# Four reorderings of instructions in an attention and ternary feed-forward kernel: the folding of the V bias, a V product, X tile 1's statistics and the squares of the extra keys

**Trace summary.** The page is one execution under the profiler, slowest core; times in us unless marked ns, Lnnn a source line. Parts: engine busy times, 40 slices in busy tenths (PEclk is TensorE's granted clock), DMA queues, the critical chain, the costliest instruction groups (busy, mean ns, idle before and its releaser), DMA issues.

```text
span 187.1 us, 3899 instructions; the slowest of 8 cores (180.0 to 187.1 us)
## 1 busy us (share of the span) xinstructions
PE 171.7 (92%) x1356; PEld 119.4 (64%) x1356; DVE 163.6 (87%) x357; ACT 154.9 (83%) x342; POOL 75.7 (40%) x54
## 2 busy tenths in 40 slices
PE   7697778799995999999999999999999999999990
PEld 7556546456671667776667675777566867666650
DVE  1789899999999769998999899987899999999942
ACT  3255338999994769999999999999999999878880
POOL 7012337799697140974747199003201002011110
PEclk9999999999998599999999999999999999999998
DMA  6899998400303117500000024540000000000033
GB/s 151 228 321 252 338 267 304 173 9 8 80 3 107 55 24 277 159 17 0 2 0 4 4 87 168 213 154 7 0 2 0 4 4 0 0 0 0 0 93 88
DMA packets 8404, 16.84 MB, mean 90 GB/s; under 512 B 2774, under 2 KB 3798, under 8 KB 8384
## 3 DMA queue, kind: packets, MB, share of 16 engines
q1 hardware_dynamic: 8380, 16.58, 29.1%
q10 hardware_dynamic: 4, 0.00, 0.0%
HBM read 15.63 MB, written 0.82 MB: 88 GB/s over the span
## 4 chain that ended last, share of the span: by engine, by line
PE 58%; DVE 14%; ACT 9%; issue 7%; POOL 5%; DMA 3%; ACTq 1%; SPq 0%
PE Z L511 12%; PE Z L690 10%; PE Z L642 7%; PE Z L635 7%; PE Z L580 4%; PE Z L714 4%; PE Z L653 4%; ACT Pb L1249 4%; DMA Yf<-yT 3%; ACT W L1128 3%; POOL kr L407 2%; POOL dr L407 2%; PE Z L704 2%; DVE kvar L1713 2%; PE Z L606 2%
## 5 line engine op out<-in xcount | busy, mean ns | idle before, releaser
L1249 ACT ACTIVATE Pb<-Z,nmax 100x345 f32<-100x345 f32 x64 | 34.8, 558 | 2.9 <-DVE nmax L1731 2.6
L407 POOL TENSOR_TENSOR kr<-kvar,half 128x16 f32<-128x16 f32 (+1 forms) x9 | 29.1, 3236 | 17.3 <-DVE kvar L1715 17.0
L1731 DVE TENSOR_REDUCE nmax<-Z 100x2 f32<-100x690 f32 x32 | 27.6, 864 | 0.0
L642 PEld LDWEIGHTS Z<-ident,Pb 100*128 100x128 f32 (+1 forms) x192 | 19.0, 147 | 7.9 <-issue 3.8
L642 PE MATMUL Z<-ident,Pb 100*128 100x100 f32 (+1 forms) x192 | 23.2, 254 | 0.2
L1263 ACT ACTIVATE PTs<-Z 128x400 f32<-128x400 f32 (+1 forms) x48 | 23.0, 515 | 0.1
L690 PE MATMUL Z<-W,XQT 128*100 128x512 fp8e4 (+1 forms) x96 | 21.7, 361 | 0.1
L635 PE MATMUL Z<-KT,QT 32*100 32x361 f32 x128 | 19.3, 511 | 2.2 <-DVE XNTlow L1673 2.1
L1128 ACT ACTIVATE W<-RAW,wscale 128x1408 int8<-128x1408 f32 x12 | 17.9, 1504 | 0.0
L1120 ACT ACTIVATE W<-RAW 128x1408 fp8e4<-128x1408 f32 x12 | 16.6, 1385 | 0.0
L690 PEld LDWEIGHTS Z<-W,XQT 128*100 128x100 bf16 x96 | 11.2, 124 | 6.2 <-issue 1.5
(11 more groups left out here) (201 smaller groups left out, 458.3 us busy)
## 6 DMA issues: line engine op xcount, KB each, us to landing
RAW<-w1r SPq DMA_DIRECT2D x4, 704.0 KB, 16.0
RAW<-w2r SPq DMA_DIRECT2D x4, 704.0 KB, 4.6
RAW<-w3r SPq DMA_DIRECT2D x4, 704.0 KB, 4.2
Yf<-yT SPq DMA_DIRECT2D x4, 361.0 KB, 7.6
wqf<-wq SPq DMA_DIRECT2D x2, 512.0 KB, 8.5
wof<-wo SPq DMA_DIRECT2D x1, 1024.0 KB, 11.5
XC<-x SPq DMA_DIRECT2D x4, 200.0 KB
out<-OUT SPq DMA_DIRECT2D x4, 200.0 KB
```

The lines of the kernel that those rows point to most:

```text
L407: pool.tensor_tensor(dst, src, half[0:rows, 0:n], ALU.pow).then_inc(ready, 1)
L642: mm = pe.transpose(S[k][0:ROWS[c], j * S1:j * S1 + S1], Pb[0:S1, g % 2, j, c * P:c * P + ROWS[c]], ident[0:S1, 0:S1])
L1249: act.activation(Pb[0:S1, g % 2, j, :], S[k][0:S1, 0:MAIN], ACT.Exp, bias=nmax[b % 2][:, h:h + 1], accum_out=rsum[b % 2][:, h:h + 1]).then ...
L1731: dve.tensor_reduce(nmax[b % 2][:, h:h + 2], Z[0:S1, k:k + 2, 0:MAIN], X, ALU.max, negate=True).then_inc(s_max, 1)
```

**Starting point.**

- time, median of three runs: 188.0 us (187.96 to 202.07)
- time of the profiled execution: 188.91 us
- its span, core 0 (the slowest): 187.1 us, mean granted clock 0.978
- cores 1, 2, 3, 4: 186.1, 186.1, 185.8, 186.1 us, clock 0.985, 0.985, 0.991, 0.991
- cores 5, 6, 7: 182.9, 180.0, 182.1 us, clock 1.000, 1.000, 0.995

**Task.**

```python
# x: (32, 100, 512), ctx: (32, 361, 256); the last 16 rows of ctx are a second set of keys ("dca")
xn = layernorm(x)
q = ln(xn @ Wq + bq) * qn_w + qn_b              # per head, 16 heads of 32
k = ln(ctx[:, :345] @ Wk + bk) * kn_w + kn_b    # per head
v = ctx[:, :345] @ Wv + bv
k_dca = ln(ctx[:, 345:] @ Wkd + bkd) * kn_dca_w + kn_dca_b
v_dca = ctx[:, 345:] @ Wvd + bvd
c = softmax(q k^T / sqrt(32)) v + softmax(q k_dca^T / sqrt(32)) v_dca
x = x + c @ Wo + bo

t = quant8(rmsnorm(layernorm(x)))               # rows rounded to 8 bits
h = silu(t @ ternary(w1)) * (t @ ternary(w2))   # 512 -> 1408
x = x + quant8(rmsnorm(h)) @ ternary(w3)        # 1408 -> 512
```

**Patch.** Four steps move within their engines' lists; no instruction is added, dropped or resized.

- VectorE: `fold_bv(2)` moves from before `low_x(2, 1)` to just before `fold_bv(3)`.
- VectorE: `stats_x(1)`, which reads X tile 1, moves from before `centre_q(0)` to after `norm_k(0, 1)`, and `norm_k(0, 0)` now stands ahead of `centre_q(0)`.
- ScalarE: `square_dca(3)` moves from after the first two V copies to before `high_y(1)`.
- TensorE: `project_k(1, 0, 5)` changes places with `project_v(0, 2, 6)`, so that this V product and `turn_k(0, 0, 2)` come first.

```diff
--- before.py
+++ after.py
@@ -735,10 +735,10 @@
             project_v(0, 0, 7)
             pe.wait_ge(dk_step, 2)
             project_v(0, 1, 4)
-            project_k(1, 0, 5)
+            project_v(0, 2, 6)
             pe.wait_ge(k_biased, 3)
             turn_k(0, 0, 2)
-            project_v(0, 2, 6)
+            project_k(1, 0, 5)
             pe.wait_ge(q_biased, 1)
             project_k(1, 1, 1)
             turn_k(0, 1, 0)
@@ -1326,10 +1326,10 @@
             high_w(Wv, wvf, slice(0, KC), wv_loaded, 16, wv_high)
             square_k(0, 2)
             root_k()
+            square_dca(3)
             high_y(1)
             copy_v(0, 0, 7)
             copy_v(0, 1, 4)
-            square_dca(3)
             square_q(0)
             affine_k(0, 0, 2)
             high_w(Wo, wof, slice(0, QC), wo_loaded, 16, wo_high)
@@ -1922,11 +1922,11 @@
             var_k(0, 2)
             refine_k()
             bias_q(0, 1)
-            stats_x(1)
+            norm_k(0, 0)
             centre_q(0)
-            norm_k(0, 0)
             var_dca()
             norm_k(0, 1)
+            stats_x(1)
             var_q(0)
             bias_k(1, 0, 5)
             moments_x(1)
@@ -1964,13 +1964,13 @@
             threshold(0, 4)
             high_y(3)
             bias_k(2, 0, 5)
-            fold_bv(2)
             low_x(2, 1)
             bias_k(2, 1, 0)
             row_max(0, 2, 1, 6)
             norm_k(1, 2)
             norm_q(1)
             row_max(0, 3, 0, 3)
+            fold_bv(2)
             fold_bv(3)
             var_k(2, 0)
             bias_q(2, 5)
```

**Predicted.** TensorE was taken to bound the kernel from 59 us on. Core 0: 187.1 - 5.5 - 2.0 = 179.6, core 5 179.5; 7.5 us off the slowest, 7.0 kept: 188.0 - 7.0 = 181.0 us, range 178.8 to 184.6.

**Outcome.** New time over old: 0.9776, so faster.

| | before | after |
|---|---|---|
| time, median of six runs | 188.19 us | 184.04 us |
| ratio, 95% interval | | 0.9776 (0.976 to 0.9792) |
| profiled execution | 188.91 us | 183.89 us |
| its span, slowest core | 187.1 us (core 0) | 182.1 us (core 7) |
| spans of all cores | 180.0 to 187.1 us | 179.9 to 182.1 us |

The time fell by 4.15 us, 2.2%. The forecast was 181.0 us, a gain of 7.0 us, in a range of 178.8 to 184.6: the direction and the range held, the size of the gain was too large by about 3 us. The fastest core did not move (180.0 and 179.9 us); cores 0 to 4, the late ones before, came down from 185.8 to 187.1 us to 181.4 to 181.9. One of the six runs before (202.07 us) and two after (200.48 and 200.68, with four cores at a granted clock near 0.85) fell into a slower state, and the ratio is taken without them.

What follows compares the result with a forecast made beforehand.

Steps and rivals of the forecast that it cites:

- the fold link is worth 5.5 us on core 0: Third bias-fold link on VectorE, ahead of X tile 2's low part: unheld after its move, core 0 gains about 5.5 us.
- The clock's part of that step: Q product behind the link on core 0: without TensorE's idling, twelve matmuls save up to 12 x 0.24 = 2.9 us.
- The wait's part: Low part of X tile 2, waiting behind the held link on core 0: comes 3.1 us earlier, near 55.9.
- core 5 gains 1.4 us from it: Same link on core 5, held only 2.62 us with the clock at full: moving it gains about 1.4 us.
- the opening brings 2.0 us: Moves in the opening, with earlier inverse root and first K turn: 2.0 us for both cores, less where weight transfers are late.
- the Newton step: In the opening: takes 1.64 us, usually 0.2; should escape GpSimd's subtraction because the high part of Y comes late enough.
- The inverse root of the extra keys: In the opening: early squares and the later read of X tile 1 let it begin near 27.2 instead of 29.40.
- another VectorE step under a subtraction: Strongest counter-case: shifted lists cause this on GpSimd, TensorE idles, and the lower clock with it costs 5 to 9 us: 188.5 us.
- a core that is late there ends late: TensorE's chain of waits from 59 to 104 us: lateness there lasts to the end; core 0 ends 4.2 us after core 5.
- ScalarE, which was expected to absorb a part after 104 us: ScalarE, nearly full after 104 us, may absorb part of the gain; so 7.0 us was kept of 7.5.

**Why the direction was right and the size was not.**

**The main cause.** The kernel is faster since the third link of the bias fold, a VectorE instruction, no longer stands where a GpSimd subtraction holds it up ahead of work that TensorE waits for. Moving that link, and nothing else, brought 188.53 to 184.75 us. The three moves in the opening alone measured 188.0 us, ratio 0.9983 with 1 inside the interval. In the kernel before, the link took 3.96 to 3.98 us on five of the eight cores instead of 0.73, the low part of X tile 2 waited behind it, TensorE idled 2.15 us, and its granted clock fell to the lower of its two levels, 1.2 of 2.4 GHz, for some us. The stretches 55 to 61 and 61 to 67 us of the slowest core, before and then after (columns: us, busy time and instructions of PE, PEld, DVE, ACT and POOL, granted clock, share and rate of the DMA engines):

```profile
55.00:61.00 6.00, 3.85 (x18) 1.67 (x16) 6.00 (x7) 3.41 (x7) 4.47 (x3) 0.87 0.34 98
61.00:67.00 6.00, 6.00 (x30) 4.05 (x32) 3.62 (x9) 3.74 (x10) 2.35 (x1) 0.56 0.12 31
```

```profile
55.00:61.00 6.00, 6.00 (x53) 3.87 (x55) 5.45 (x10) 6.00 (x13) 4.06 (x3) 1.00 0.39 121
61.00:67.00 6.00, 5.67 (x49) 4.18 (x38) 5.93 (x12) 5.95 (x14) 2.91 (x1) 1.00 0.06 8
```

TensorE shows 6.00 us busy at a clock of 0.56 with 30 matmul records, and 5.67 at 1.00 with 49: a full row of busy time hid a slow engine.

**What held the link** was GpSimd's subtraction for Y of batch 3. On core 0 before, it and the low part of X tile 2 stood like this beside the link, which ran from 55.08 to 59.06 us:

```profile
56.80 1.71 POOL L404 TENSOR_TENSOR Y1low<-Yf,Y1high 128x722 fp32r<-128x722 f32 x1
...
58.98 0.56 DVE L1673 TENSOR_TENSOR XNTlow<-Z,XNThigh 128x400 fp32r<-128x400 f32 x1
```

With that subtraction given to VectorE and the link left in its old place, the link took 0.74 us and the kernel 184.87 us, though VectorE had 0.9 us more to do. The link reads two operands from SBUF, and so does the subtraction. The Trainium skill, SBUF — State Buffer, under "Who interferes with whom", says that a VectorE instruction with two SBUF inputs contends with a GpSimd instruction that reads SBUF, and that the port pair they share is an exclusive lock. The trace agrees for the subtraction: 3.98 us with it, 0.74 without. It does not for GpSimd's root: the 0.74 us lie wholly inside a root that also reads SBUF. That such a lock is what holds the link is argued from this; the runs show only that the hold goes with the subtraction.

**The step "the fold link is worth 5.5 us on core 0"** was mis-sized: from the first scores to the Q product of tile 3 that core took 36.81 us, and a late core after the change 32.16, which is 4.65. Up to the first transpose of Q tile 1, right behind the Q product of tile 2, the step held: 27.78 us before, 22.05 after, 5.7 less. From there to the Q product of tile 3 it took 9.03 us before and 10.11 after, and 1.1 us went back. The prediction knew that the moved link would take 0.73 us in its new place, and put that at nothing in the sum. With the moved link done on 16 of its 512 columns, 0.22 us long, the way from the first scores to the Q product of tile 3 fell from 32.16 us to 31.51 to 31.63 on six cores: VectorE's list, not TensorE, sets the pace there. It is the work in the list that counts and not that VectorE became full: on core 5 before, with the link in its old place and the clock at full, VectorE was as busy between 61 and 67 us (5.93 of 6.00) and the same piece took 9.18 us.

**The clock's part of that step** was forecast as up to 2.9 us. With filler matmuls that kept the clock at full while the link stayed held, the whole way took 33.94 us, 2.9 below core 0 and 1.3 below cores 1 to 4. That 2.9 came out on core 0 is partly luck. It was worked out as 12 x 0.24 from the lengths of matmul rows, which overlap; the matmuls start 0.42 us apart at the lower clock against 0.23, so the Q product itself lost 2.4 us (5.24 against 2.86), and the scores ahead of it another 0.7 (1.52 instead of 0.85 us for four), which was not counted.

**The wait's part** was forecast as 3.1 us, and the low part did come that much earlier after the first scores. Of it 1.8 us are left at the end of the stretch (33.94 to 32.16). Where the hold was taken away by moving the subtraction, with the link in its old place, the way took 31.6 us: the hold cost 2.3 us there, and the link's new place gives 0.5 of it back.

**The step "core 5 gains 1.4 us from it"** fell. On cores 5 to 7 the link was held for only 2.6 us and the clock stayed; they took 32.0 to 32.3 us from the first scores to the Q product of tile 3, and the late cores after the change take 32.16. Without the hold and with the link in its old place it is 31.6 us, so there were 0.4 to 0.7 us to gain, and the link's own time in its new place took them.

**Core 0 was the extreme of its eight.** The sum was made from it because it was the slowest. Its lower clock lasted longest (Q product of tile 2 with its wait for the turn 5.24 us, against 3.96 to 4.42 on cores 1 to 4), and its profiled execution was 0.7 us above the median. On the other late cores the way from the first scores to the Q product of tile 3 fell by about 3.1 us (35.28 to 32.16), not 4.65. Neither kind is rare: in 16 of 28 later executions of the kernel before, all of 186.4 to 190.1 us, the slowest core had a mean granted clock of 0.978 or less, as core 0 has, and in 12 it had 0.982 to 0.991, as the others. A link worth 3.1 to 4.65 us, with something under 1 us from the opening, makes the 4.15 us measured; which core is late changes from one execution to the next.

**The step "the opening brings 2.0 us"** gave well under 1 us: 188.53 to 188.0 alone, which is within the noise, and ratio 0.9776 with it against 0.9817 for the link alone, whose intervals overlap. In the traces the latest of the eight first scores came at 38.5 to 39.0 us in the five kernels without the opening's moves and at 37.7 to 38.1 in the three with them. The first turn of K came 2.0 us earlier on core 0, as forecast (26.72, before 28.68), and the Newton step did escape (0.21 instead of 1.64 us). The inverse root of the extra keys was forecast near 27.2 and began at 28.39 on core 0 (before 29.40). The subtraction for Y that had held the Newton step now held another VectorE instruction with two SBUF operands, the centring of Q: 1.53 instead of 0.69 us, ahead of that root. A norm of K with two such operands ran beside the same subtraction in its usual 0.68 us, and there the subtraction's own row grew from 1.80 to 2.89 us, so such a meeting can cost either side. The saving on holds is 1.43 - 0.84 = 0.6 us. And VectorE is busy for 13.09 of the 13.5 us before the first scores, so an earlier root moves little by itself. The prediction named this danger (another VectorE step under a subtraction), but only for the case in which TensorE idles and the clock falls, at 5 to 9 us; where that was seen, in the kernel before, wait and clock together cost 3.1 to 4.65 us.

**Where the first scores came earliest, it was given back.** Core 1 after had its first scores at 35.92 us, and needed 33.89 instead of 32.16 us from there, since it ran ahead of its weights:

```profile
28.11 1.92 ACT L1132 ACTIVATE Wohigh<-wof 128x2048 fp32r<-128x2048 f32 x1 [1.38 <-DMA wof<-wo]
...
36.63 1.38 ACT L1120 ACTIVATE W<-RAW 128x1408 fp8e4<-128x1408 f32 x1 [0.76 <-DMA RAW<-w1r]
```

ScalarE's first exponential began 4.48 us after the first scores there and 2.74 us after them on core 7, the same 1.7 us. How early a core starts is in part chance: with the opening unchanged the first scores began between 35.48 and 39.02 us on the cores of the kernel before.

**The step "a core that is late there ends late"** held: from the Q product of tile 3 to the end every core took 111.8 to 112.3 us in both kernels. ScalarE, which was expected to absorb a part after 104 us, absorbed nothing.

**Left open:** why the link was held for 3.98 us on some cores and 2.6 on others. On cores 5 to 7 its row ends 0.4 us after the subtraction's begins, on cores 0 to 4 it ends 0.55 us after the subtraction has ended. Only the starts on GpSimd and VectorE differ, by some tenths of a us, and no run separates them.

**What to carry to other kernels.**

A row much longer than its twins (3.98 against 0.73 us) is a hold: look at what the neighbouring engine runs beside it. Then count what the next limit leaves of the gain: an instruction moved out of a hold still takes its own time in its new place, where another engine may wait for it. If an instruction escapes such a hold, look for the next one that falls under the same neighbour. With eight cores, sum each group of cores by itself: only the late group could gain here, and the fastest core did not move.

**What the runs showed that was not expected.**

- A hold begins before the GpSimd row that goes with it. The link's row starts at 55.08 us and is 3.25 us longer than its own work, the subtraction's row lasts only 1.71 us from 56.80, and without the subtraction the link ran in 0.74 us beside the same root. Times of GpSimd rows are rough, but on cores 5 to 7 the hold was over when the subtraction's row began.
- The lower clock cost 1.3 to 2.9 us behind an idle time of about 2 us, and matmuls worth 2.05 us in that gap kept the clock at full; 3.84 us of them kept it too, but delayed the work by 1.5 us.
